# A decoder layer on eight cores: second layer norm by row tile, value steps and output half steps moved, masks outermost

### What does this kernel compute?

```python
# x, ctx: (8, 256, 1024); 32 query heads, 8 key/value heads, head size 32
x = x + attn(layernorm(x), Wq, Wk, Wv, Wo)          # causal, rotary positions
x = x + xattn(layernorm(x), ctx, ctx, Wq, bq, Wk, bk, Wv, bv, Wo, bo)   # no mask
x = x + fp8_linear(layernorm(x), weight, weight_scale)  # activations quantised by blocks of 128
# attn and xattn: softmax(q @ k.T / sqrt(32)) @ v, then @ Wo
```

### What was edited?

- The norm "h" is split in two: row tile 0 is normalised and transposed after five of the eight output steps of row tile 1; row tile 1 is transposed after two of the value steps of the second layer.
- Only the first eight value steps of the second layer stand ahead of its timeline; the other eight, and all sixteen of the first, are spread over slots 7 to 23.
- Output steps of row tile 0 become half steps, five halves of which stand further ahead: three of them in slots 64 to 66, ahead of the last unit's maxima (slot 68).
- In the causal attention the mask products come first and last in a unit's maxima and scores instead of behind each tile.
- The chunk order becomes V1.0, Q1.0, Q1.1, V1.1; the load of the biases and scales (bv, ws, bo) moves from behind V1.0 to behind O0.5; GpSimd adds the output bias ahead of Q1.2's split instead of Q1.6's.

```diff
-               + [f"K1.{i}" for i in range(K_CHUNKS)] + [f"V1.{i}" for i in range(V_CHUNKS)]
-               + [f"Q1.{i}" for i in range(UNITS)] + [f"O1.{i}" for i in range(O_CHUNKS)]
+               + [f"K1.{i}" for i in range(K_CHUNKS)] + ["V1.0", "Q1.0", "Q1.1", "V1.1"]
+               + [f"Q1.{i}" for i in range(2, UNITS)] + [f"O1.{i}" for i in range(O_CHUNKS)]
...
-CONST_AFTER = CHUNK["V1.0"]
+CONST_AFTER = CHUNK["O0.5"]
...
-KEYS_AT = [{6: "K0.0", 10: "K0.1"}, {0: "K1.0", 4: "K1.1"}]
+KEYS_AT = [{6: "K0.0", 10: "K0.1"}, {0: "K1.0", 3: "K1.1"}]
...
+OUT_AT = {64: [(0, 0)], 65: [(1, 0)], 66: [(2, 0)], 69: [(0, 1), (1, 1)], 72: [(2, 1), (3, 0)], 73: [(3, 1), (4, 0)],
+          78: [(4, 1), (5, 0)], 82: [(5, 1)], 83: [(6, 0), (6, 1)], 84: [(7, 0), (7, 1)]}
...
-                 out=(69, 72, 73, 78, 82, 83, 84, 85)),
+                 out=OUT_AT),
...
-V_AT = [SLOT, 2 * SLOT]
+VALUE_STEPS = [{(7, 0): range(0, 4), (11, 0): range(4, 8), (15, 0): range(8, 10), (16, 1): range(10, 12),
+                (19, 0): range(12, 14), (23, 0): range(14, 16)},
+               {(15, 0): range(8, 11), (16, 1): range(11, 13), (23, 0): range(13, 16)}]
+VALUES_AT = 25
...
-NORMS = [("x", range(TT)), ("h", range(TT))] + [("y", range(tt, tt + 1)) for tt in range(TT)]
-H_AT = [4, 7]
+NORMS = [("x", range(TT))] + [(phase, range(tt, tt + 1)) for phase in "hy" for tt in range(TT)]
+NORM = {"x": 0, "h": 1, "y": 1 + TT}
+H0_AT, H1_AT = 5, 2
...
# GpSimd
-            for c in range(CHUNK["O0.3"], CHUNK["Q1.6"]):
+            for c in range(CHUNK["O0.3"], CHUNK["Q1.2"]):
                 split(c)
 
             pool.wait_ge(xn_ready, 2 * TT)
...
# ScalarE
             timeline(0)
-            for i in range(V_CHUNKS):
-                split_hi(act, scalar_copy, CHUNK[f"V1.{i}"])
-            tile_high("K1.0")
-            rsqrt_guess(1)
-            tile_high("K1.1")
-            for tt in range(TT):
-                for half in range(2):
-                    transposed_high("h", tt, half, ht)
-            for u in range(2):
-                split_hi(act, scalar_copy, CHUNK[f"Q1.{u}"])
+            rsqrt_guess(NORM["h"])
+            split_hi(act, scalar_copy, CHUNK["V1.0"])
+            for half in range(2):
+                transposed_high("h", 0, half, ht)
+            split_hi(act, scalar_copy, CHUNK["Q1.0"])
+            rsqrt_guess(NORM["h"] + 1)
+            tile_high("K1.0")
+            split_hi(act, scalar_copy, CHUNK["Q1.1"])
+            tile_high("K1.1")
+            for half in range(2):
+                transposed_high("h", 1, half, ht)
+            split_hi(act, scalar_copy, CHUNK["V1.1"])
             timeline(1)
...
# VectorE
             timeline(0)
-            residual_variance("O0", 1)
-            normalise(1)
+            residual_variance("O0", NORM["h"])
+            normalise(NORM["h"])
+            for half in range(2):
+                transposed_low("h", 0, half, ht)
+            residual_variance("O0", NORM["h"] + 1)
+            normalise(NORM["h"] + 1)
             for i in range(K_CHUNKS):
                 tile_low(f"K1.{i}")
...
# TensorE, maxima (scores likewise, key tile 1 before key tile 0)
+                if causal:
+                    for g in range(G):
+                        nc.tensor.matmul(by_block_of_heads[:, g, 0, 0:P], identb[:, :], mask_qk[:, :],
+                                         start=True, stop=False)
                 for qt in range(2):
...
-                    if causal:
-                        for g in range(G):
-                            last = nc.tensor.matmul(by_block_of_heads[:, g, qt, qt * P:(qt + 1) * P], identb[:, :],
-                                                    mask_qk[:, :], start=False, stop=True)
...
+                if causal:
+                    for g in range(G):
+                        last = nc.tensor.matmul(by_block_of_heads[:, g, 1, P:S], identb[:, :], mask_qk[:, :],
+                                                start=False, stop=True)
...
# TensorE, timeline
+                    for n in VALUE_STEPS[attn].get((sl, 1), ()):
+                        project_values(attn, n, of_values[attn])
...
-                    if attn == 0 and sl + 1 in V_AT:
-                        i = V_AT.index(sl + 1)
-                        for n in range(i * KT, (i + 1) * KT):
-                            project_values(0, n, ht)
+                    for n in VALUE_STEPS[attn].get((sl, 0), ()):
+                        project_values(attn, n, of_values[attn])
...
-                        output_step(f"O{attn}", on, 0, k)
+                        for k, half in at.out[sl]:
+
+                            pe.wait_ge(on_lo, unit_of(attn, k) + 1)
+                            output_step(f"O{attn}", on, 0, k, [half])
...
                 for k in range(KT):
+                    if attn == 0 and k == H0_AT:
+                        transpose_in("h", 0)
                     output_step(f"O{attn}", on, 1, k)
...
-            for n in range(2 * KT):
-                if n in H_AT:
-                    transpose_in("h", H_AT.index(n))
+            for n in range(KT):
+                if n == H1_AT:
+                    transpose_in("h", 1)
                 project_values(1, n, ct)
```

More of the change, by code:

```diff
@@ L80 @@
             + [("O0.0", 4), ("O0.1", 5), ("O0.2", 0), ("O0.3", 1)]
-            + [("K1.0", 2), ("K1.1", 3), ("V1.0", 6), ("V1.1", 7), ("h0", 4), ("h1", 5), ("h2", 0), ("h3", 1)]
+            + [("h0", 4), ("h1", 5), ("K1.0", 2), ("K1.1", 3), ("V1.0", 6), ("V1.1", 7), ("h2", 0), ("h3", 1)]
             + [(f"K1.{i} {g}", g) for i in range(K_CHUNKS) for g in range(G)]
@@ L106, in __init__ @@
         self.out = out
-        self.slots = max(self.out[-1], SLOT * (UNITS - 1) + self.norm_low - PULL) + 1
+        self.slots = max(max(self.out), SLOT * (UNITS - 1) + self.norm_low - PULL) + 1
+OUT_AT = {64: [(0, 0)], 65: [(1, 0)], 66: [(2, 0)], 69: [(0, 1), (1, 1)], 72: [(2, 1), (3, 0)], 73: [(3, 1), (4, 0)],
+          78: [(4, 1), (5, 0)], 82: [(5, 1)], 83: [(6, 0), (6, 1)], 84: [(7, 0), (7, 1)]}
 TIMES = [Offsets(high=9, low=10, maxes=12, turn=15, scores=23, exps=26, pv=29, den=1, refine=5, high2=6, low2=7,
-                 out=(69, 72, 73, 78, 82, 83, 84, 85)),
+                 out=OUT_AT),
          Offsets(high=8, low=9, maxes=12, turn=15, scores=23, exps=25, pv=29, den=1, refine=4, high2=5, low2=6,
-                 out=(69, 72, 73, 78, 82, 83, 84, 85))]
-V_AT = [SLOT, 2 * SLOT]
+                 out=OUT_AT)]
+VALUE_STEPS = [{(7, 0): range(0, 4), (11, 0): range(4, 8), (15, 0): range(8, 10), (16, 1): range(10, 12),
+                (19, 0): range(12, 14), (23, 0): range(14, 16)},
+               {(15, 0): range(8, 11), (16, 1): range(11, 13), (23, 0): range(13, 16)}]
+VALUES_AT = 25
 CONST_DMAS = 3
@@ L351, in load_up_to @@
                     n = loaded[0]
-                    if BEFORE[n] and CHUNK_NAMES[BEFORE[n][-1]][0] in "QK":
-                        wait_full(sp, CHUNK_NAMES[BEFORE[n][-1]])
+                    held = CHUNK_NAMES[BEFORE[n][-1]] if BEFORE[n] else "-"
+                    if held[0] in "QK" or (held[0] == "V" and held[3:] == "1"):
+                        wait_full(sp, held)
+                    elif held[0] == "V":
+                        sp.wait_ge(chunk_begun, CHUNK[f"V{held[1]}.1"] + 1)
                     elif BEFORE[n]:
@@ L358, in load_up_to @@
                     elif PLACE[n][0] == "C":
-                        sp.wait_ge(chunk_begun, CHUNK["Q1.0"] + 1)
+                        wait_full(sp, "V1.1")
                     elif PLACE[n][0] == "H":
@@ L454, in _ @@
             added.then_inc(bias_added, 1)
-            for c in range(CHUNK["Q1.6"], CHUNK["F.0"]):
+            for c in range(CHUNK["Q1.2"], CHUNK["F.0"]):
                 split(c)
@@ L553, in _ @@
             timeline(0)
-            for i in range(V_CHUNKS):
-                split_hi(act, scalar_copy, CHUNK[f"V1.{i}"])
+            rsqrt_guess(NORM["h"])
[4 more added lines that the diff above has]
+            rsqrt_guess(NORM["h"] + 1)
             tile_high("K1.0")
-            rsqrt_guess(1)
+            split_hi(act, scalar_copy, CHUNK["Q1.1"])
             tile_high("K1.1")
-            for tt in range(TT):
-                for half in range(2):
-                    transposed_high("h", tt, half, ht)
-            for u in range(2):
-                split_hi(act, scalar_copy, CHUNK[f"Q1.{u}"])
+            for half in range(2):
+                transposed_high("h", 1, half, ht)
+            split_hi(act, scalar_copy, CHUNK["V1.1"])
             timeline(1)
-            rsqrt_guess(2)
+            rsqrt_guess(NORM["y"])
             split_hi(act, scalar_copy, CHUNK["F.6"])
@@ L568, in _ @@
             transposed_high("y", 0, 0, on)
-            rsqrt_guess(3)
+            rsqrt_guess(NORM["y"] + 1)
             transposed_high("y", 0, 1, on)
@@ L764, in timeline @@
                                                 ALU.subtract).then_inc(on_lo, 1)
-                    if attn == 0 and sl == V_AT[-1]:
```

(61 more changed lines are left out.)

### What does the profiler show before the change?

How to read it: one execution, slowest core, us unless ns; L and a number is a source line. 1 busy time by engine, 2 the same in 40 slices (tenths; PEclk the granted TensorE clock), 3 DMA queues, 4 the chain that set the end, 5 groups by cost and what they waited for, 6 DMA issues and landing times.

```text
span 279.5 us, 6214 instructions; the slowest of 8 cores (270.5 to 279.5 us)
## 1 busy us (share of the span) xinstructions
PE 246.0 (88%) x2651; PEld 203.2 (73%) x2651; DVE 151.9 (54%) x288; ACT 113.5 (41%) x178; POOL 150.4 (54%) x81
## 2 busy tenths in 40 slices
PE   3898998999999699999598789999979999877995
PEld 3898886778877466789597677787756668765784
DVE  2645466366765541424364534666666049999621
ACT  1555401655546425210255606676654850301000
POOL 4299253624997413003308995555688993843310
PEclk9999999999999899999979979999999999979999
DMA  6998428022210200047973402225034004000021
GB/s 149 299 333 297 165 76 290 15 77 76 77 52 28 77 1 2 0 96 132 333 301 142 144 11 73 77 77 201 28 123 183 2 0 142 10 0 0 2 75 75
DMA packets 9119, 29.66 MB, mean 106 GB/s; under 512 B 1146, under 2 KB 1540, under 8 KB 9092
## 3 DMA queue, kind: packets, MB, share of 16 engines
q1 hardware_dynamic: 8496, 28.22, 31.1%
q10 hardware_dynamic: 596, 1.05, 1.0%
HBM read 28.22 MB, written 1.05 MB: 105 GB/s over the span
## 4 chain that ended last, share of the span: by engine, by line
PE 55%; DVE 16%; DMA 10%; ACT 9%; issue 5%; SPq 3%; POOL 1%; ACTq 0%; DVEq 0%
PE acc L975 10%; PE acc L815 10%; DMA w_raw<-in_chunks 10%; PE acc L817 8%; PE acc L816 8%; PE heads L927 6%; PE heads L961 4%; ACT probs_b L515 4%; ACT probs_a L515 3%; PE heads L932 2%; DVE mx L744 2%; PE acc L941 1%; DVE rs L609 1%; PE heads L905 1%; DVE xn L693 1%
## 5 line engine op out<-in xcount | busy, mean ns | idle before, releaser
L341 POOL TENSOR_TENSOR w_lo<-w_raw,w_hi 128x1024 fp32r<-128x1024 f32 x44 | 104.6, 2398 | 95.0 <-ACT w_hi L475 94.8
L475 ACT ACTIVATE w_hi<-w_raw 128x1024 fp32r<-128x1024 f32 x44 | 45.2, 1058 | 27.9 <-DMA w_raw<-in_chunks 21.8
L744 DVE TENSOR_REDUCE mx<-heads 128x4 f32<-128x1024 f32 (+1 forms) x32 | 33.5, 1088 | 26.6 <-PE heads L932 14.8
L815 PE MATMUL acc<-ht_hi,w_hi 128*128 128x256 f32 x144 | 43.9, 305 | 3.5 <-DVE mneg L736 1.2
L816 PE MATMUL acc<-ht_hi,w_lo 128*128 128x256 f32 x144 | 41.3, 287 | 0.0
L817 PE MATMUL acc<-ht_lo,w_hi 128*128 128x256 f32 x144 | 41.3, 287 | 0.0
L815 PEld LDWEIGHTS acc<-ht_hi,w_hi 128*128 128x128 f32 x144 | 27.9, 194 | 8.5 <-issue 7.4
L816 PEld LDWEIGHTS acc<-ht_hi,w_lo 128*128 128x128 f32 x144 | 28.0, 194 | 0.2
L817 PEld LDWEIGHTS acc<-ht_lo,w_hi 128*128 128x128 f32 x144 | 28.1, 195 | 0.0
L927 PE MATMUL heads<-keys,part 32*128 32x256 f32 (+1 forms) x384 | 17.8, 301 | 8.5 <-ACT probs_b L515 5.5
L927 PEld LDWEIGHTS heads<-keys,part 32*128 32x128 f32 x384 | 13.7, 189 | 12.1 <-issue 10.5
(11 more groups left out here) (191 smaller groups left out, 505.0 us busy)
## 6 DMA issues: line engine op xcount, KB each, us to landing
w_raw<-in_chunks SPq DMA_DIRECT2D x44, 512.0 KB, 6.5
xres<-in_x SPq DMA_DIRECT2D x4, 256.0 KB, 4.4
c_raw_lo<-in_ctx SPq DMA_DIRECT2D x2, 512.0 KB, 7.5
out_x<-xres ACTq DMA_DIRECT2D x4, 256.0 KB, 2.2
bo_sb<-in_bo SPq DMA_DIRECT2D x1, 512.0 KB, 12.1
c_raw_hi<-in_chunks SPq DMA_DIRECT2D x1, 512.0 KB, 6.0
c_raw_lo<-in_chunks SPq DMA_DIRECT2D x1, 512.0 KB, 6.8
h_raw_hi<-in_chunks SPq DMA_DIRECT2D x1, 512.0 KB, 3.2
```

The source lines that it names most:

```text
L341: tensor_tensor(lo, raw_place(c), hi.bitcast(FP32), ALU.subtract).then_inc(lo_split[PLACE[c]], 1)
L475: return nc.scalar.activation(dst, src, ACT.Copy)
L744: nc.vector.reduce_max(mx[n % 2][:, qt, :].rearrange("p (g d) -> p g d", d=HD)[:, :, 0], by_block_of_heads[:, :, qt, 0:nk], AX.X).then_inc ...
L815: high = nc.tensor.matmul(dst, left[0], right[0], start=first, stop=False)
```

### How long did it take before?

| what | before |
|---|---|
| time, median of 3 (lowest to highest) | 282.23 us (280.02 to 282.56) |
| profiled execution | 281.27 us; span of its slowest core 279.5 us |
| spans of the 8 cores | 270.5 to 279.5 us |
| TensorE busy | 246.0 us (88%), 2651 matmuls |
| VectorE, ScalarE, GpSimd busy | 151.9, 113.5, 150.4 us |
| DMA | 29.66 MB, mean 106 GB/s |
| chain that ended last | PE 55%, DVE 16%, DMA 10%, ACT 9%, issue 5%, SPq 3% |

### Did it help?

The edit saved 5.9% of the run time.

The changed kernel takes 264.99 us (263.62 to 269.11) against 282.23 us; the ratio is 0.9406, with a 95% interval of 0.9362 to 0.945. The ratio is taken over executions in the faster of two states alone, so it is not the quotient of these medians. The profiled execution takes 265.44 us.

A forecast was written before the change was run, and what follows sets the result against it. TensorE, busy 88% of the span, was taken to set the pace; gains of 4 us (layer boundary), 4 (second ramp), 1.5 (first ramp) and 0.5 (output half steps) sum to 10 us, 282.2 to 272 us, range 268 to 278.

The forecast's parts named there:

- the largest hole: Between the layers: second-norm transposes wait 3.4 us, ScalarE taking V1.1's late split before the inverse root; gain 4 us.
- The feared way to end slower: New waits for on_lo and second-tile transposes lower the clock; GpSimd's bias addition delays Q1.2's projection: 284 us; slower 0.03.
- The clock term: Lowered clock: 1.5 us at 0.83 behind the layer-boundary hole, about 1.7 us at 0.66 in the second attention's ramp.
- the output half steps: Ahead of each attention's last maxima: fill 2.18 us, about 1.8 us returns as a wait for on_lo; gain 0.5 us.
- boundary and second ramp together: Layer boundary and second attention's ramp: filling waits and sparing the lowered clock gains 4 us each.
- The 1 us taken back for draining the second tile: Layer boundary: 1 us deducted because the second tile's halves must be drained behind only six value steps.
- the first ramp: First attention's ramp: 1.95 us idle in a 15 us window; gain 1.5 us.
- The masks: Mask products reordered: counted as nothing; fewer switches between row-group and whole-array products can only help.

The follow-up runs named there:

- the run with the joint norm: The changed kernel with both row tiles of the second layer norm normalised together again, behind the output product: 270.2 us, ratio 0.9598.

### Why was the prediction wrong?

The direction and the place were right: the kernel became faster because TensorE's waits at the layer boundary and in the ramps were filled. The size was wrong, 10 us forecast and 17.2 measured: the terms for the lowered clock, for the waits and for the masks were all too small, and the account of the largest hole held for some cores only. The feared way to end slower did not come: behind the new waits for the attention's output, 1.3 us in the first attention, the clock stayed at 1.00, and TensorE had no wait for the second layer's projection splits.

**Main cause of the outcome.** The change fills TensorE's waits in the two ramps and at the layer boundary, and with the holes goes most of the lowered clock that followed them. In the changed kernel the slowest core waits 0.6 us in all from 113 to 162 us; in the kernel before it waited 7.8 us there (118 to 176 us). Of the 15.8 us between the two profiled spans, 9.7 are idle time of TensorE (33.5 to 23.8 us) and 6.1 are busy time (246.0 to 239.9 us) with as many matmuls. Of these 6.1, the clock makes up about 5 us: 15 us at a mean clock of 0.89, 10 at 0.83 and 5 at 0.66 before, all at 1.00 after, give an estimate of 1.7 us each. Another 0.9 us stand in units whose mask products changed place. The timed executions fit this: core spans at a mean clock of 0.993 or more differ by 10.6 us (271.8 on average, from three spans only, and 261.2), and the slowest core by 17.0. In the kernel before, the hole of 2.2 us at the end of the first attention was followed by a lowered clock on seven of the eight cores, 0.50 (1.2 GHz) from 95 to 100 us on four of them; the metric is the slowest of eight.

**The clock term was mis-sized.** The prediction took 3.2 us for a lowered clock, from the two windows where the slowest core's page showed one between the layers. It counted none for the hole of 2.2 us ahead of the first attention's last maxima, so that its 3.2 stand against an estimate of 5 us on that core, and it gave the output half steps 0.5 us, because the fill comes back as a wait for on_lo, the low part of the attention's output. The trade was read correctly (2.18 us went, 1.3 came back), but with the output steps put back whole the kernel took 270.16 us against 265.56. In that run one core kept its clock behind the hole and had the changed kernel's pace there, 8.95 us from one transposed maxima to the next; the slowest core fell to half and took 12.0. In the second attention it took 9.7 us instead of 8.0. That is 4.7 us on the slowest core, all of it clock: the half steps are worth about nothing in time filled and some 4.6 us in clock kept. The Trainium skill ("TensorE: Matmul & The Clock Gate", section "Terms") prices this as the throttled time times the share of the clock that is missing. By that rule the two windows of that core behind the first hole, at 0.84 and 0.50, 5 us each, give an estimate of 0.8 + 2.5 = 3.3 us; measured are 3.1.

**The largest hole was read from one core.** The prediction took the wait of 3.4 us for the normalised rows as the kernel's, and V1.1's load behind bo as its reason. The reason holds for that core: there V1.1's split waited 9.67 us for its load, ahead of the inverse root. But four cores of the same execution had no such wait, and three others waited 0.9 to 1.9 us. Moving the bo load alone, in the kernel before, took the wait away on every core and gave 280.57 us beside 281.59; in its profiled execution another core ended last, with a clock of 0.66 behind the first attention's hole and 0.82 from 250 to 277 us. Undone in the changed kernel, the same line costs 8.0 us (273.51 us): there the late load makes five cores wait 1.6 to 4.4 us, three of them with a lowered clock behind it, while the others keep their pace.

**The waits were undercounted by about 3 us.** For boundary and second ramp together 8 us were forecast, and the slowest profiled core gained 10.8. The 1 us taken back for draining the second tile did not come; a wait of 1.1 us for a weight split and 0.6 us for the negated maxima, which the view of the kernel before has beside the two that were priced, were left out:

```profile
PE acc L815 <- POOL w_lo L341: 1.1, 1, 1.1
PE acc L815 <- DVE mneg L736: 0.6, 1, 0.6
```

For the first ramp 1.5 us were taken from the idle time of one window; it gained 2.9, of which 2.4 go again when the value steps are put back in blocks. The masks were counted as nothing. Five units of the first attention, which had no wait to lose but whose mask products changed place, became 0.9 us shorter; moving the masks was not tried alone.

**What is worth most.** Undone one at a time in the changed kernel (265.56 us), the value steps cost 8.9 us (274.49), the load order 8.0 (273.51), the output half steps 4.6 (270.16) and the norm by row tile 4.6 (270.2). As shares of the kernel before, run beside each of them, these are 0.9746, 0.9721, 0.9594 and 0.9598, against 0.942 with nothing undone; the intervals, 0.005 to 0.008 either way, do not tell the first two apart, nor the last two. Together the four cost 26.1 us, more than the whole gain: with the load late, the few cores whose hole is open again set the end, and in the other three runs part of the cost is a lowered clock, behind a hole or in the last stage. Of the norm's 4.6 us only 1.4 stand at the boundary, and of the value steps' 8.9 only 5.2 in the ramps. In both runs the clock was about 0.81 in the last stage on most cores. Two cores of the kernel before show that too, so how much of the two costs belongs to the steps undone, and why the clock was lower there, stays open.

### What carries over to other kernels?

When a metric is the slowest of eight cores, read the spans and clocks of all cores before pricing a wait: a hole on one core's page may be that core's alone. Price a TensorE hole by its length and by the lowered clock that the rows show behind it; work moved into it can pay even if the same wait comes back elsewhere. Steps without a deadline, such as value products, are the filler to spread over a pipeline's ramps.

### What did the hardware show that was not expected?

The same program with the same hole of 2.44 us kept its whole clock on one core and fell to 0.50 on another, in one execution: 8.95 against 12.0 us for the same work. The other six cores took 10.4 to 12.0 us.

In two variants of the changed kernel the mean clock of the last 24 to 25 us was 0.81 to 0.82 on most cores, while core 2 in the run with the joint norm stayed at 1.00 beside core 0 of its die at 0.82. In the kernel before, cores 4 and 5 had 0.82 from 250 to 275 us and cores 6 and 7 had 1.00; with the bias load alone moved there, it was cores 6 and 7. The Trainium skill ("TensorE: Matmul & The Clock Gate", section "Seeing it yourself") states that a peak-current limit takes a whole die to 13/16 of the clock, 0.8125, once three of its cores run dense matmuls. The level fits these rows; the whole die does not, and before the last stage the cores had run at 1.00 for most of the span. No run here shows what set it off.
